# Small attentions: the maximum is subtracted on GpSimd, the shifted scores are transposed, and the exponential is taken as they leave PSUM

### What is the reference?

```python
q = (x @ Wq + bq).reshape(heads)           # 256 queries
k, v = (src @ Wk + bk), (src @ Wv + bv)    # 512 keys, 512 keys, 512 + 256 keys
scores = einsum(q, k) * scale + mask
attn = softmax(scores, axis=-1)
out = einsum(attn, v) @ Wo + bo            # then residual, and a gate or a norm
```

### What does the change do?

The exponential moves behind the transposes. GpSimd subtracts the maximum from the tile in SBUF, TensorE transposes the shifted scores, and ScalarE takes the exponential of the whole transposed tile from PSUM into the SBUF tile that the value product reads; the copies of the transposed tile, on VectorE and ScalarE, are gone. Transposed tiles have two buffers: two banks in the first two attentions, two pairs of banks in the third, whose scores now have one pair instead of two. The places of the value products and chunks among the tiles are set anew.

```diff
@@ class Small
-        self.NSB = 4 // self.parts
-        self.ahead, self.max_ahead, self.exp_ahead = self.NSB, self.NSB, max(1, self.NSB - 1)
-        self.NPB = 8 // self.parts
+        self.NSB = 4 if self.parts == 1 else 1
+        self.E = 1
+        self.NS = self.GT // self.E
+        self.ahead = 4 if self.parts == 1 else 3
+        self.NPB = 8 if self.parts == 1 else 4
...
+        self.before_turns, self.after_turns, self.late_before, self.late_after = {}, {}, {}, {}
+        for j in range(2 * self.UQ):
+            step = 2 * j + 4 if self.E == 2 else 4 * j + 6
+            now = step < self.NS
+            (self.before_turns if now else self.late_before)[step % self.NS] = ("av", j)
+            (self.after_turns if now else self.late_after)[step % self.NS] = ("back", j)
...
-L1 = Small("l1", 32, 8, 8, 512, 8.0 ** -0.5, 5, 6, 3)
-L2 = Small("l2", 16, 16, 16, 512, 0.25, 5, 7, 2)
-L3 = Small("l3", 16, 16, 16, 768, 1.0 / 16, 4, 9, 3)
+L1 = Small("l1", 32, 8, 8, 512, 8.0 ** -0.5, 2, 8, 3)
+L2 = Small("l2", 16, 16, 16, 512, 0.25, 2, 9, 2)
+L3 = Small("l3", 16, 16, 16, 768, 1.0 / 16, 2, 9, 3)
@@ small_attention
         if L.parts == 1:
             s_bank = lambda g: sh.one(g % 4)[:, 0:PW].rearrange("p (c k) -> p c k", c=1)
         else:
-            s_bank = lambda g: sh.bank[g % 2][:, :, 0:PW]
+            s_bank = lambda g: sh.bank[0][:, :, 0:PW]
+        if L.parts == 1:
+            t_pair = lambda e: sh.one(4 + e % 2)[:, 0:PW].rearrange("p (c k) -> p c k", c=1)
+        else:
+            t_pair = lambda e: sh.bank[1 + e % 2][:, :, 0:PW]
@@ gpsimd
+            with pool.Fori(0, B) as b:
+                for g in range(GT):
+                    pool.wait_ge(max_ready, TILE.after(b, g))
+                    pool.nop().then_inc(waits_taken_pool, 1)
+                    pool.tensor_scalar(probs[:, g % L.NPB, :], probs[:, g % L.NPB, :],
+                                       neg_max[:, g % L.NPB:g % L.NPB + 1], None, ALU.subtract).then_inc(shifted, 1)
@@ tensor
             def turn(it, g):
-                pe.wait_ge(exp_ready, TILE.after(it, g))
-                for c in range(L.parts):
-                    m = part_of(g, c)
-                    pe.wait_ge(pt_copied[m % 2], PARTS.after(it, m // 2 - 1))
-                    for s in range(TP):
-                        last = pe.transpose(sh.one(4 + m % 2)[:, s * P:(s + 1) * P],
-                                            probs[:, g % L.NPB, (c * TP + s) * P:(c * TP + s + 1) * P], sh.ident[:])
-                    last.then_inc(turned, 1)
+                pe.wait_ge(shifted, SHIFT.after(it, g))
+                if g % E == 0:
+                    pe.wait_ge(pt_ready, EXPS.after(it, g // E - 2))
+                for s in range(KT):
+                    half, at = s // TP, s % TP
+                    last = pe.transpose(t_pair(g // E)[:, half, at * P:(at + 1) * P],
+                                        probs[:, g % L.NPB, s * P:(s + 1) * P], sh.ident[:])
+                last.then_inc(turned, 1)
@@ tensor, round_of: order of one step
+                for e in range(L.NS):
+                    for g in range(e * E + L.ahead, (e + 1) * E + L.ahead):
+                        if g < GT:
+                            scores(it, g)
+                        elif not last:
+                            scores(it + 1, g - GT)
+                    if e in L.late_before and not first:
+                        mix(it - 1, L.late_before[e])
+                    if e in L.before_turns:
+                        mix(it, L.before_turns[e])
+                    for x in L.chunk_at.get(e, []):
+                        if x in L.v_chunks or not last:
+                            chunk(it, x)
+                    for g in range(e * E, (e + 1) * E):
+                        turn(it, g)
+                    if e in L.late_after and not first:
+                        mix(it - 1, L.late_after[e])
+                    if e in L.after_turns:
+                        mix(it, L.after_turns[e])
@@ scalar
-            def exp(it, g):
-                act.wait_ge(max_ready, TILE.after(it, g))
-                to = probs[:, g % L.NPB, :].rearrange("p (c k) -> p c k", c=L.parts)
-                at = neg_max[:, g % L.NPB:g % L.NPB + 1]
-                act.activation(to, to, ACT.Exp, bias=at,
-                               scale=-1.0).then_inc(exp_ready, 1)
-
-            def pt_part(it, g):
...
+            def exp(it, e):
+                j, h = e * E // 4, e * E % 4
+                act.wait_ge(turned, TURN.after(it, (e + 1) * E - 1))
+                act.wait_ge(mix_done, pt_free(it, j))
+                to = pt[:, j % 2, h:h + E, :, :].rearrange("p h s q -> p (h s) q")
+                act.activation(to.rearrange("p (c s) q -> p c s q", c=L.parts), t_pair(e).rearrange("p c (s q) -> p c s q", s=TP),
+                               ACT.Exp, scale=-1.0).then_inc(pt_ready, 1)
@@ vector
-            def pt_part(it, g):
-                for c in range(L.parts):
-                    m = part_of(g, c)
-                    if m % 2 == 0:
-                        dve.wait_ge(turned, TURN.after(it, m))
-                        dve.wait_ge(mix_done, pt_free(it, g))
-                        dve.tensor_copy(pt[:, g // 4 % 2, g % 4, c * TP:(c + 1) * TP, :],
-                                        sh.one(4 + m % 2)[:, 0:PW].rearrange("p (s q) -> p s q", s=TP))\
-                           .then_inc(pt_copied_dve, 1)
```

More of the change, by code:

```diff
@@ L787, with __init__ @@
 class Small:
-    def __init__(self, name, heads, hd, kv_heads, keys, scale, mix_from, early_from, early_step):
+    def __init__(self, name, heads, hd, kv_heads, keys, scale, values_at, early_from, early_step):
         self.name, self.NH, self.HD, self.KVH, self.SK, self.scale = name, heads, hd, kv_heads, keys, scale
@@ L812, in __init__ @@
         for i, x in enumerate(self.v_chunks):
-            self.chunk_at.setdefault((3 if self.KT == 4 else 1) + i, []).append(x)
+            self.chunk_at.setdefault(values_at + i, []).append(x)
         for i, x in enumerate(self.early):
@@ L818, in __init__ @@
         self.n_mix = {x: n for n, x in enumerate(self.mixes)}
[L820 to L826, removed]
+        self.before_turns, self.after_turns, self.late_before, self.late_after = {}, {}, {}, {}
[4 more added lines that the diff above has]
+            (self.after_turns if now else self.late_after)[step % self.NS] = ("back", j)
+        self.n_late = 2 * len(self.late_before) + 2
+        self.late_before[5 - self.E] = ("turn", 0)
+        self.late_after[5 if self.E == 1 else 3] = ("out", 0)
         self.CHUNK = Steps(len(self.v_chunks) + len(self.early), len(self.early))
@@ L846, in small_attention @@
 def small_attention(nc, sh, L, k_src, weights, cols_dram, rows_dram, mask_dram, gate_dram, dest):
-    HD, UQ, GT, KH, SK, KT, PW = L.HD, L.UQ, L.GT, L.KH, L.SK, L.KT, L.PW
+    HD, UQ, GT, KH, SK, KT, PW, E = L.HD, L.UQ, L.GT, L.KH, L.SK, L.KT, L.PW, L.E
     key_mask = L is not L1
@@ L853, in small_attention @@
     TILE = Steps(GT, 4)
-    TURN = Steps(GT * L.parts, L.NPB * L.parts)
-    PARTS = Steps(GT * L.parts // 2, 1)
+    SHIFT = Steps(GT)
+    TURN = Steps(GT, L.NPB)
+    EXPS = Steps(L.NS, 2)
     MIX = Steps(len(L.mixes), len(L.mixes))
@@ L895, in small_attention @@
                  "w_high w_split cols_ready gate_ready chunk_done chunk_high chunk_used q_full_ready q_high "
-                 "scores_ready max_ready exp_ready turned pt_copied_dve pt_copied_act mix_done mix_used "
-                 "attn_high inv_ready result_ready stack_loaded0 stack_loaded1 waits_taken_dve waits_taken_sp")
+                 "scores_ready max_ready shifted turned pt_ready mix_done mix_used "
+                 "attn_high inv_ready result_ready stack_loaded0 stack_loaded1 waits_taken_dve waits_taken_sp waits_taken_pool")
         (queries_stored, keys_stored0, keys_stored1, weights_loaded, small_loaded, x_loaded, src_loaded, mask_loaded, mask_copied, mask_row_steps, setup_done,
          w_high, w_split, cols_ready, gate_ready, chunk_done, chunk_high, chunk_used, q_full_ready, q_high,
-         scores_ready, max_ready, exp_ready, turned, pt_copied_dve, pt_copied_act, mix_done, mix_used,
-         attn_high, inv_ready, result_ready, stack_loaded0, stack_loaded1, waits_taken_dve, waits_taken_sp) = map(sem, names.split())
+         scores_ready, max_ready, shifted, turned, pt_ready, mix_done, mix_used,
+         attn_high, inv_ready, result_ready, stack_loaded0, stack_loaded1, waits_taken_dve, waits_taken_sp, waits_taken_pool) = map(sem, names.split())
         stack_loaded = (stack_loaded0, stack_loaded1)
         keys_stored = (keys_stored0, keys_stored1)
-        pt_copied = (pt_copied_dve, pt_copied_act)
         NSM = 2 + (L is L2)
@@ L910, in small_attention @@
         else:
-            s_bank = lambda g: sh.bank[g % 2][:, :, 0:PW]
+            s_bank = lambda g: sh.bank[0][:, :, 0:PW]
[3 more added lines that the diff above has]
```

(46 more changed lines are left out.)

### What does the profiler show before the change?

The page is one execution under the profiler, slowest core; times in us unless marked ns, Lnnn a source line. Parts: engine busy times, 40 slices in busy tenths (PEclk is TensorE's granted clock), DMA queues, the critical chain, the costliest instruction groups (busy, mean ns, idle before and its releaser), DMA issues. The chain is left out here.

```text
span 2221.8 us, 52851 instructions
## 1 busy us (share of the span) xinstructions
PE 1953.6 (88%) x16584; PEld 1682.1 (76%) x16584; DVE 1581.0 (71%) x4169; ACT 1289.0 (58%) x2688; POOL 548.1 (25%) x979
## 2 busy tenths in 40 slices
PE   4999999999689999999979699999449985888868
PEld 3888898988578989888867577777337774777757
DVE  5766766767566767766765598798748884787765
ACT  2655555655255555655543488688337773766652
POOL 2444444444134444444431000000120002000001
PEclk7999999999799999999989799999769997999999
DMA  5000000000000000000010311110145415434320
GB/s 190 24 18 19 19 14 19 19 5 20 17 6 21 15 19 19 9 16 19 20 41 1 107 32 55 56 33 17 43 124 125 125 34 148 86 94 88 72 56 19
DMA packets 60090, 103.87 MB, mean 47 GB/s; under 512 B 8770, under 2 KB 32776, under 8 KB 59156
## 3 DMA queue, kind: packets, MB, share of 16 engines
q1 hardware_dynamic: 58916, 101.04, 16.4%
q10 hardware_dynamic: 1008, 0.70, 0.1%
HBM read 66.82 MB, written 18.87 MB: 39 GB/s over the span
## 5 line engine op out<-in xcount | busy, mean ns | idle before, releaser
L356 POOL TENSOR_TENSOR probs<-probs,denom 128x512 f32<-128x512 f32 x256 | 266.4, 1040 | 503.9 <-DVE denom L694 501.6
L683 DVE CUSTOM_DVE_ANT_0 junk<-bank,zeros,lk_pair 128x512 f32<-128x512 f32 x256 | 189.8, 746 | 43.6 <-PE bank L41 40.6
L1187 ACT ACTIVATE l1probs<-l1probs,l1neg_max 128x512 f32<-128x512 f32 x256 | 183.7, 722 | 50.5 <-DVE l1neg_max L1289 48.8
L571 ACT ACTIVATE probs<-bank,neg_max 128x512 f32<-128x512 f32 x256 | 176.0, 687 | 61.1 <-DVE neg_max L683 61.0
L1289 DVE CUSTOM_DVE_ANT_0 l1probs<-bank,l1mask 128x512 f32<-128x512 f32 x256 | 175.0, 686 | 33.4 <-PE bank L1083 27.4
L700 DVE TENSOR_TENSOR pt_lo<-bank,pt_hi 128x512 fp32r<-128x512 f32 x256 | 172.4, 674 | 6.5 <-ACT pt_hi L584 6.5
L584 ACT ACTIVATE pt_hi<-bank 128x512 fp32r<-128x512 f32 x256 | 152.4, 595 | 35.9 <-PE bank L466 35.9
L1094 PE MATMUL bank<-ident,l1probs 128*128 128x128 f32 x1024 | 161.1, 280 | 9.2 <-ACT l1probs L1187 6.1
L1289 DVE CUSTOM_DVE_ANT_1 l3probs<-bank,l3zeros 128x768 f32<-128x768 f32 x128 | 122.2, 955 | 60.0 <-PE bank L1083 57.5
L39 PE MATMUL bank<-pt_hi,v_hi 128*128 128x256 f32 x512 | 153.9, 300 | 7.9 <-DVE xs L670 5.7
L1094 PEld LDWEIGHTS bank<-ident,l1probs 128*128 128x128 f32 x1024 | 122.1, 143 | 41.5 <-issue 15.7
(11 more groups left out here) (378 smaller groups left out, 6045.3 us busy)
## 6 DMA issues: line engine op xcount, KB each, us to landing
raw<-in_packs_dram SPq DMA_DIRECT2D x17, 768.0 KB, 4.1
l3k_stack<-l_k_rows SPq DMA_DIRECT2D x48, 192.0 KB
l2k_stack<-l_k_rows SPq DMA_DIRECT2D x48, 128.0 KB
raw<-in_packs_dram SPq DMA_DIRECT2D x17, 277.0 KB, 2.7
wq_all<-in_wq_dram SPq DMA_DIRECT2D x2, 2048.0 KB, 8.0
l1q_stack<-l_q_rows SPq DMA_DIRECT2D x96, 32.0 KB
l2q_stack<-l_q_rows SPq DMA_DIRECT2D x48, 64.0 KB
l3q_stack<-l_q_rows SPq DMA_DIRECT2D x48, 64.0 KB
```

The costliest lines, as they stand in the source:

```text
L356: pool.tensor_tensor(probs[:, g % NPB, :], probs[:, g % NPB, :], denom[:, g % NPB:g % NPB + 1].broadcast_to([P, S]), ALU.mult)\
L571: act.activation(probs[:, g % NPB, :], s_bank(g), ACT.Exp, bias=neg_max[:, at], scale=SC0, accum_out=total[:, at]).then_inc(exp_ready, 1)
L683: dve.tensor_tensor_reduce(out=junk[:, g % 2, :], in0=s_bank(g), in1=zeros[:].broadcast_to([P, S]), scale=-SC0, scalar=lk_pair[:, b * QT + ...
L1187: act.activation(to, to, ACT.Exp, bias=at, scale=-1.0).then_inc(exp_ready, 1)
```

### How long did it take before?

| what | value |
|---|---|
| measured time, median of 3 | 2226.09 us |
| span of the profiled execution | 2221.8 us |
| busy, whole span: TensorE, weight loads, VectorE, ScalarE, GpSimd | 1953.6, 1682.1, 1581.0, 1289.0, 548.1 us |
| first small attention, first score matmul to last | 1246.2 to 1564.9 us: 318.7 us, 256 tiles, 1.245 us each |
| second | 1649.7 to 1820.7 us: 171.0 us, 128 tiles, 1.34 us each |
| third | 1866.2 to 2141.9 us: 275.7 us, 128 tiles, 2.15 us each |
| 1300 to 1500 us (first): TensorE, VectorE, ScalarE, GpSimd busy of 200 us | 190.39, 173.66, 158.37, 0 us; granted clock 0.97 |
| 1940 to 2100 us (third): the same, of 160 us | 142.18, 126.84, 107.67, 0 us; granted clock 1.00 |
| exponential of a tile, ScalarE, 128x512 (line 1187) | 722 ns |

### Did it help?

The edit cost 7.1% of the run time.

The changed kernel takes 2386.8 us (2383.75 to 2388.45, four runs) against 2226.7 us: ratio 1.0713, interval 1.0697 to 1.0728. It is 160 us slower.

| stage | before | after | difference |
|---|---|---|---|
| first small attention, 256 tiles | 318.7 us | 399.0 us, 1.56 us a tile | +80.3 us |
| second, 128 tiles | 171.0 us | 202.1 us, 1.58 us a tile | +31.1 us |
| third, 128 tiles | 275.7 us | 318.3 us, 2.49 us a tile | +42.6 us |

What follows compares the result with a forecast made beforehand. TensorE, about 1.06 us a tile, was taken as the busiest engine, with GpSimd's subtraction just under or beside it. Three attentions' terms summed as 2226 - 32 - 10 + 3 = 2187 us, range 2145 to 2228 us.

Steps and rivals of the forecast that it cites:

- the price of the subtraction: Small attentions, GpSimd: subtracting the maximum takes 0.8 to 1.1 us a tile, just under or beside TensorE's 1.06 us.
- its strongest rival: First two attentions: GpSimd's subtraction, about 1.45 us, becomes the bound at 1.55 us a tile; about 2325 us; slower outcomes 0.14.
- a draw: Third attention, losing its second pair of score banks: about 2.2 us a tile against 2.15 us, 5 us more at most.
- the mechanism: Third attention, single pair of score banks: the next scores cannot start before the 955 ns maximum ends.
- its price on a bare tile: Third attention, tile without other TensorE work: scores about 0.65 us, two handovers and the maximum make about 1.9 us.
- the price of a tile with other work: Third attention: tiles with a projection or a value product take 2.3 us and more.
- The gain of the first two attentions: First attention: 1.12 us a tile against 1.245 us, 32 us less; second: 128 x 0.08 = 10 us less.
- VectorE and ScalarE did fall well below TensorE: Small attentions, copies removed: VectorE falls to about 0.9 us a tile, ScalarE to about 0.8 us; TensorE 1.06 us.

### Why was the prediction wrong?

**The main cause: GpSimd's subtraction takes 1.55 to 1.58 us a tile and sets the beat of the first two small attentions.** In the first attention of the changed kernel GpSimd was busy for 195.8 of 200 us, and a tile took 1.56 us against 1.245 us before. When the same subtraction was written as a tensor by tensor operation, with the column of maxima broadcast over the tile's columns, it took 1.04 us and the kernel 2246.7 us, 140 us less than with the change as it was made; the two attentions took 301.7 and 170.9 us in place of 399.0 and 202.1 us. With only one column subtracted the kernel took 2248.8 us, no less. An operation of 1.04 us is thus hidden; at 1.58 us it is the bound. Against the kernel before, these two stages grew by 80 and 31 us, 111 of the 160 us; 43 us more are the third attention's.

**The step that failed: the price of the subtraction.** The prediction put it at 0.8 to 1.1 us, from a 128x512 multiply by a broadcast column (1040 ns) and a 128x256 cast (400 ns) on GpSimd. Neither was a tensor by scalar operation. The only group of tensor by scalar arithmetic in the trace of before, with two scalars, was left out; on 17 columns it was dearer than a tensor by tensor operation, and that was the warning:

```profile
L323 POOL TENSOR_SCALAR learned<-raw 128x17 f32<-128x17 f32 x34 | 14.8, 448 | 0.0
...
L329 POOL TENSOR_TENSOR learned<-learned,raw 128x17 f32<-128x17 f32 x34 | 7.3, 237 | 1.4
```

The prediction named this failure as its strongest rival, with 1.45 us for the operation, 1.55 us a tile and 2325 us for the kernel, but gave all slower outcomes together 0.14. (Its 75 us for the first attention are 78 us by its own tile times.)

The Trainium skill, GPSIMD Engine Reference, section 4.1 (Engine selection), says of GpSimd that "1-input is roughly line-rate" and that two-input operations are about twice as slow as on VectorE. By that rule the tensor by scalar form would be the cheaper one. The runs show otherwise: 1.57 us with a column as the scalar and 1.49 us with a constant, against 1.04 us for the two-input form with a broadcast column. Why the tensor by scalar form is slower no run shows.

**It was not contention with VectorE.** With VectorE idle, 512 columns less a constant took 1.49 us and 256 columns less a per-partition scalar took 0.91 us, which with 0.29 us for one column gives 1.54 us for 512 columns; beside VectorE's maxima the median was 1.57 us. Single subtractions of the first attention took up to 2.08 us, but the mean of its 256 is only 10 ns above the median. In the third attention GpSimd's 128x768 operation took 2202 to 2217 ns beside maxima that read PSUM and one SBUF tile. The Trainium skill, SBUF — State Buffer, section "Who interferes with whom", says that a VectorE instruction with at most one SBUF input, outside its 2-port performance modes, does not contend with GpSimd. The 15 ns between the shortest and the longest agree with that, though no row shows the mode in which the maxima ran.

**The third attention was called a draw, and lost 43 us (318.3 against 275.7 us), of which GpSimd's length explains little.** With the short form of the subtraction it still took 314.8 us. Two things were shown to cost it: one pair of score banks where there had been two, and a later key stack.

The first is the single pair of score banks. With the short form the weight loads of the scores waited 58.6 us for the maximum of the tile before (with the matmuls behind them counted too, 101 us); with two pairs put back as well, that wait fell to 1.4 us (2.0 us), the stage to 267.0 us and the kernel to 2200.9 us. That run also took the exponential by half tiles, and the share of this was not separated. One pair in place of two in the kernel before, and nothing else, cost 24 us (2249.6 us).

The second is the key stack of the next batch, the SBUF tile with its keys, which a DMA fills: the matmuls of the scores waited 13.2 us for it at three changes of batch, against 1.2 us before. With the projections two tiles earlier that wait was gone, and the kernel fell from 2246.7 to 2233.9 us. This wait appears in no sentence of the prediction.

Of the first the mechanism was right, and so was its price on a bare tile, one with transposes alone: put at 1.9 us, it took 1.86 us (median of 66 tiles with the short form). What was too low is the price of a tile with other work, put at 2.3 us and more: these took 2.9 us on average, waits for the key stack included, and so the mean tile 2.46 us where the prediction had 2.2 us. Yet what the single pair costs lies on the bare tiles. With two pairs put back a bare tile took 1.19 us (median), while one with a value product took 2.7 us and one with a projection 2.4 us either way; in sum the bare tiles make 36 of the 48 us between the two runs. This is the timeline of the third attention with the short form and one pair:

```profile
1992.56 0.30 PEld L1097 LDWEIGHTS bank<-l3k_stack,l3q_stack 65*128 65x128 f32 x2
...
1993.39 0.96 DVE L1290 CUSTOM_DVE_ANT_1 l3probs<-bank,l3zeros 128x768 f32<-128x768 f32 x1
...
1994.41 0.30 PEld L1097 LDWEIGHTS bank<-l3k_stack,l3q_stack 65*128 65x128 f32 x2 [0.82 <-DVE l3neg_max L1290]
1994.41 0.62 PE L1097 MATMUL bank<-l3k_stack,l3q_stack 65*128 65x384 f32 x2 [0.58 <-DVE l3neg_max L1290]
...
1994.96 1.25 PEld L1120 LDWEIGHTS bank<-l3pt,l3values 128*32 128x32 f32 x48 [0.25 <-issue]
...
1995.25 0.96 DVE L1290 CUSTOM_DVE_ANT_1 l3probs<-bank,l3zeros 128x768 f32<-128x768 f32 x1 [0.89 <-PE bank L1097]
...
1996.41 0.64 PEld L1107 LDWEIGHTS bank<-ident,l3probs 128*128 128x128 f32 x6 [0.20 <-issue]
...
1997.13 0.30 PEld L1097 LDWEIGHTS bank<-l3k_stack,l3q_stack 65*128 65x128 f32 x2
```

From the scores of one tile (the weight load at 1994.41 us) to the next (1997.13 us) it is 2.72 us with a value product between them; the weight loads of the value product take 1.25 us, and the transposes and one more transpose come behind it, and by then the maximum has been done for 0.9 us. The bare tile ahead of it, from 1992.56 us, takes 1.85 us; there the loop is the scores, the maximum from 1993.39 us, and the next scores 0.06 us after it ends.

The clock that TensorE was granted fell too, and no run separates its share. Over the third attention it was 0.99 before and 0.92 with the short form, 0.94 with two pairs put back and 0.95 with the earlier projections. With the short form TensorE waited 4.24 us for a key stack, and the six weight loads of the next transposes took 1.40 us in place of 0.75 us, which is its lower level, 1.2 in place of 2.4 GHz:

```profile
1918.14 0.75 PEld L1107 LDWEIGHTS bank<-ident,l3probs 128*128 128x128 f32 x6
1923.12 0.50 PEld L1097 LDWEIGHTS bank<-l3k_stack,l3q_stack 65*128 65x128 f32 x2 [4.24 <-DMA l3k_stack<-l3mask_row]
1923.61 1.40 PEld L1107 LDWEIGHTS bank<-ident,l3probs 128*128 128x128 f32 x6
```

The kernel before with one pair kept 0.98 and still lost 24 us, so the pair costs time even where the clock hardly fell. In the first attention the granted clock was 0.97 before, 0.92 in the changed kernel and 0.95 with the short form.

**The gain of the first two attentions was too high.** The prediction put 32 and 10 us on taking the copies out of TensorE's way. With GpSimd's length out of the way too, the first gained 14 to 18 us over four runs and the second 0 to 1 us. The term was sized by all the idle time of TensorE's weight loads, 43 us in a stretch of 200 us; but only 10.8 us of that was put down to the copy, and these 10.8 us are all that the weight loads of the whole stage, 319 us, have of it. Over the whole stage the weight loads of scores, transposes and value products sat idle 82 us before, and 64 us with one column subtracted. The fall of 18 us is near the 16 us that the stage gained in that run. Of the 82 us, 54 us were "issue", time for which the profile shows no releaser; 47 us of it were still there without the copies.

**What held.** VectorE and ScalarE did fall well below TensorE: in 200 us of the first attention they were busy for 110 and 88 us, TensorE for 168 us. The exponential from PSUM took 598 ns for 128x512, less than the 722 ns of the old one in SBUF. The idea of the change is good for 25 us: with the short subtraction and two pairs of score banks the kernel took 2200.9 us against 2225.6 us. In the change as made, the long subtraction and the single pair hid that gain.

### What carries over to other kernels?

Before work is moved to an idle engine, price it from a row of that engine with the same operation, and not only the same size; if there is none, price the dearest form that the trace shows, and set that against the tile's beat. An engine that is idle can be the bound with one operation per tile. When a buffer is taken from one side to serve the other, write down the loop through that buffer for every kind of tile, and compare it kind by kind with the kernel before; an average hides which tiles pay. Of the idle time in front of an engine, count on only what is put down to the removed instruction; of the rest little may come back (here 7 of 54 us).

### What did the runs show of the hardware?

On GpSimd, float32 in SBUF, 128x512: tensor less a per-partition scalar 1.55 to 1.58 us, tensor less a constant 1.49 us, tensor less a broadcast column, by a tensor by tensor operation, 1.04 us. For 128x768 the first form takes 2.21 us and the last 1.47 us. The same arithmetic costs half as much again when it is written as tensor by scalar. A tensor by tensor operation is not always that short: with two full 128x512 inputs and an output of type fp32r it took 1.29 to 1.46 us in the kernel before.
